# A convolution's residual addition on ScalarE and GpSimd in place of VectorE

## What was changed

The additions leave VectorE: ScalarE copies the turned half from its bank to a new tile `conv_tm`, and GpSimd adds that to the tiles. Only the second half of the last image keeps its addition on VectorE. The tile statistics stay on VectorE and move to steps 3 and 11 of the next image. TensorE's next turn into the bank waits for the copy, not for the addition. In the last stage `stored` becomes one semaphore and `scattered` eight.

```diff
+            conv_tm = [sb(f"conv_tm{h}", [P, CT, P], scope=ph) for h in range(HALF)]
...
-            T0_AT = (15, 6)
+            OUT_AT = (15, 5)
+            T0_AT = (16, 7)
+            STATS_AT = (3, 11)
...
                         def turn_back(n, h):
                             w(pe, "conv_kept", HALF * n + h + 1)
-                            w(pe, "t0", HALF * n + h)
+                            w(pe, "conv_out", HALF * n + h)
...
+                        def turned_out(n, h):
+                            w(act, "conv_turned", HALF * n + h + 1)
+                            w(act, "t0", HALF * (n - 1) + h + 1)
+                            act.activation(conv_tm[h][:, :, :], backb[:, :].rearrange("p (j c) -> p j c", c=P), ACT.Copy).then_inc(S["conv_out"], 1)
...
+                            if g == OUT_AT[0] and has(0):
+                                turned_out(n, 0)
+                            if g == OUT_AT[1] and has(-1) and not (isinstance(n, int) and n == BATCH):
+                                turned_out(n - 1, 1)
...
+                        def t0(n, h):
+                            w(pool, "conv_out", HALF * n + h + 1)
+                            tiles = tok[:, bass.ds(n * BT + h * CT, CT), :]
+                            pool.tensor_tensor(tiles, tiles, conv_tm[h][:, :, :], ALU.add).then_inc(S["t0"], 1)
...
+                            if g == T0_AT[0] and has(0):
+                                t0(n, 0)
+                            if g == T0_AT[1] and has(-1) and not (isinstance(n, int) and n == BATCH):
+                                t0(n - 1, 1)
...
-                        def t0(n, h):
+                        def t0_last(n, h):
                             w(dve, "conv_turned", HALF * n + h + 1)
+                            w(dve, "t0", HALF * n + h)
                             tiles = tok[:, bass.ds(n * BT + h * CT, CT), :]
                             dve.tensor_tensor(tiles, backb[:, :].rearrange("p (j c) -> p j c", c=P), tiles, ALU.add).then_inc(S["t0"], 1)
...
-                            if g == T0_AT[0] and has(0):
-                                t0(n, 0)
-                            if g == T0_AT[1] and has(-1):
-                                t0(n - 1, 1)
-                            if g == T0_AT[0] + 1 and has(0):
-                                w(dve, "t0", HALF * n + 1)
-                            if g == T0_AT[1] + 1 and has(-1):
-                                w(dve, "t0", HALF * n)
+                            if g == T0_AT[1] and has(-1) and isinstance(n, int) and n == BATCH:
+                                t0_last(n - 1, 1)
+                            for h in range(HALF):
+                                if g == STATS_AT[h] and has(-1):
+                                    w(dve, "t0", HALF * (n - 1) + h + 1)
...
-                            if g == T0_AT[0] + 1 and has(0):
-                                for j in range(CT):
-                                    t0_stats(n, 0, j)
-                            if g == T0_AT[1] + 1 and has(-1):
-                                for j in range(CT):
-                                    t0_stats(n - 1, 1, j)
+                            for h in range(HALF):
+                                if g == STATS_AT[h] and has(-1):
+                                    for j in range(CT):
+                                        t0_stats(n - 1, h, j)
...
-            stored = [sem(f"stored{r}", ph) for r in range(YR)]
+            stored = sem("stored", ph)
...
-            scattered = [sem(f"scattered{r}", ph) for r in range(RY)]
+            RS = 8
+            scattered = [sem(f"scattered{r}", ph) for r in range(RS)]
...
-                            pool.wait_ge(scattered[(n - FREE) % RY], 16 * ((n - FREE) // RY + 1))
+                            pool.wait_ge(scattered[(n - FREE) % RS], 16 * ((n - FREE) // RS + 1))
```

More of the change, by code:

```diff
@@ L243, in conv_attn_moe @@
                   "reduced", "redu_high", "redu_ready", "taps", "products", "rounds",
-                  "conv_kept", "conv_turned", "t0", "sel_loaded")}
+                  "conv_kept", "conv_turned", "conv_out", "t0", "sel_loaded")}
             x_loaded = [sem(f"x_loaded{s}", ph) for s in range(2)]
             TURN_AT = (13, 4)
-            T0_AT = (15, 6)
+            OUT_AT = (15, 5)
+            T0_AT = (16, 7)
+            STATS_AT = (3, 11)
             CHAIN = 6
@@ L1838, in all_scattered @@
                     def all_scattered(slots):
-                        for r in range(RY):
-                            sp.wait_ge(scattered[r], 16 * len(range(r, slots, RY)))
+                        for r in range(RS):
+                            sp.wait_ge(scattered[r], 16 * len(range(r, slots, RS)))
                     def load(c):
@@ L1848, in store @@
                         sp.wait_ge(S["both"], c + 1)
-                        sp.dma_start(out_t[:, c * CT:(c + 1) * CT, :], tok[:, c * CT:(c + 1) * CT, :]).then_inc(stored[c % YR], 16)
+                        sp.dma_start(out_t[:, c * CT:(c + 1) * CT, :], tok[:, c * CT:(c + 1) * CT, :]).then_inc(stored, 16)
                     all_dispatched(FIRST)
@@ L1877, in _ @@
                         store(c)
-                    for r in range(YR):
-                        sp.wait_ge(stored[r], 16 * len(range(r, CHUNKS, YR)))
+                    sp.wait_ge(stored, 16 * CHUNKS)
                 @block.gpsimd
@@ L1886, in scatter @@
                         pool.indirect_dma_start(mixed, bass.IndirectOffsetOnAxis(sidx[n % RY][:, :], 0), yt[n % RY][:, :], None
-                                                ).then_inc(scattered[n % RY], 16)
+                                                ).then_inc(scattered[n % RS], 16)
                         if n >= FREE:
-                            pool.wait_ge(scattered[(n - FREE) % RY], 16 * ((n - FREE) // RY + 1))
+                            pool.wait_ge(scattered[(n - FREE) % RS], 16 * ((n - FREE) // RS + 1))
                             pool.sem_inc(S["y_free"], 1)
@@ L1909, in _ @@
                                 add(t // CT)
-                    for r in range(RY):
-                        pool.wait_ge(scattered[r], 16 * len(range(r, SLOTS, RY)))
+                    for r in range(RS):
+                        pool.wait_ge(scattered[r], 16 * len(range(r, SLOTS, RS)))
                     for c in range(EARLY - 1, CHUNKS):
@@ L2005, in store @@
                         act.wait_ge(S["both"], c + 1)
-                        act.dma_start(out_t[:, c * CT:(c + 1) * CT, :], tok[:, c * CT:(c + 1) * CT, :]).then_inc(stored[c % YR], 16)
+                        act.dma_start(out_t[:, c * CT:(c + 1) * CT, :], tok[:, c * CT:(c + 1) * CT, :]).then_inc(stored, 16)
                     act.preload_act_table(ACT.Silu)
@@ L2026, in _ @@
                         store(c)
-                    for r in range(YR):
-                        act.wait_ge(stored[r], 16 * len(range(r, CHUNKS, YR)))
+                    act.wait_ge(stored, 16 * CHUNKS)
                 @block.vector
```

## The computation

```python
def _L0_conv_ref(x, W1, b1, W2, b2):      # K = 3, G = 8 groups of 16 channels
    wgt = jnp.einsum('bhwc,cd->bhwd', x, W1) + b1
    wgt = jnp.einsum('bhwd,de->bhwe', wgt, W2) + b2
    ...
    out = jnp.einsum('bgokhw,bgckhw->bgchw', wgt, out)   # 9 taps times shifted pixels, summed
    ...
x = x + _L0_conv_ref(_gn(x), ...)          # _gn: group normalisation
t = _to_tokens(x)
t = t + _L1_attn_ref(_ln_t(t), ...)        # _ln_t: needs mean and variance of each token of x
t = t + _L1_ffn_ref(_ln_t(t), ...)
```

## Baseline

| | |
|---|---|
| time, median of 3 (lowest to highest) | 895.41 us (894.57 to 895.7) |
| profiled execution, and its span | 894.97 us, 893.1 us |
| busy over the span: PE, DVE, ACT, POOL | 85%, 67%, 51%, 55% |
| from 41 to 174 us: PE, DVE, ACT, POOL | 115.55, 116.84, 38.59, 15.17 us of 133.00 |
| one image, from 100.00 to 118.47 us | 18.47 us |
| turn of the next image on TensorE (L356) ends | 116.87 us (115.83 + 1.04) |
| additions L595 | 16, 681 ns each |
| granted clock of TensorE, 41 to 174 us | 1.00 |

### Its profile

The page is one execution under the profiler, slowest core; times in us unless marked ns, Lnnn a source line. Parts: engine busy times, 40 slices in busy tenths (PEclk is TensorE's granted clock), DMA queues, the critical chain, the costliest instruction groups (busy, mean ns, idle before and its releaser), DMA issues. The chain is left out here.

```text
span 893.1 us, 20361 instructions
## 1 busy us (share of the span) xinstructions
PE 759.7 (85%) x5338; PEld 645.8 (72%) x5338; DVE 596.6 (67%) x1975; ACT 459.0 (51%) x1287; POOL 492.7 (55%) x577
## 2 busy tenths in 40 slices
PE   4888998547988888958999997399999999999990
PEld 3333333246988888946898886389999999999990
DVE  5799888765667777741477677346666666688882
ACT  3233342046666666626766655145555555576661
POOL 1111121044677788866348887557777764466663
PEclk9899999978899999977999998589999999999995
DMA  6010000040000000000201111144333332356644
GB/s 181 28 46 23 23 0 0 1 125 1 2 1 1 2 1 1 2 0 1 64 23 46 43 47 54 33 117 102 85 88 88 86 85 64 91 161 172 178 146 126
DMA packets 60040, 52.23 MB, mean 58 GB/s; under 512 B 9548, under 2 KB 53284, under 8 KB 59940
## 3 DMA queue, kind: packets, MB, share of 16 engines
q1 hardware_dynamic: 49856, 32.96, 14.1%
q0 software_dynamic: 8448, 17.45, 5.8%
q10 hardware_dynamic: 1636, 0.60, 0.2%
HBM read 28.29 MB, written 22.69 MB: 57 GB/s over the span
## 5 line engine op out<-in xcount | busy, mean ns | idle before, releaser
L1886 POOL DMA_INDIRECT mixed<-yt,sidx x136 | 131.0, 963 | 86.6 <-ACT yt L2019 52.2
L1273 POOL DMA_INDIRECT xs<-hx,didx x128 | 124.4, 972 | 42.1 <-issue 31.7
L1961 PE MATMUL bank<-w2T,hmt 128*128 (+1 forms) x816 | 113.7, 275 | 0.0
L626 DVE TENSOR_TENSOR res<-bank,norm 128x512 f32<-128x512 f32 x144 | 95.1, 685 | 19.6 <-PE bank L378 17.8
L1961 PEld LDWEIGHTS bank<-w2T,hmt 128*128 128x128 f32 (+1 forms) x816 | 101.7, 191 | 0.2
L2041 DVE TENSOR_TENSOR hm<-bank,sl 128x342 f32<-128x342 f32 x136 | 69.9, 514 | 39.6 <-ACT sl L1986 35.2
L476 POOL TENSOR_TENSOR redu<-redu_full,redu 32x512 fp32r<-32x512 f32 x16 | 20.2, 1276 | 129.7 <-ACT redu L448 129.7
L2035 DVE TENSOR_TENSOR xl<-bank,xh 128x128 fp32r<-128x128 f32 x136 | 39.5, 290 | 58.4 <-ACT xh L1981 58.2
L378 PEld LDWEIGHTS bank<-redu,w_taps 128*128 128x128 f32 x144 | 24.8, 190 | 73.5 <-DVE res L626 44.9
L378 PE MATMUL bank<-redu,w_taps 128*128 128x512 f32 x144 | 63.2, 478 | 15.8 <-DVE res L626 14.1
L1986 ACT ACTIVATE sl<-bank 128x342 f32<-128x342 f32 x136 | 62.1, 457 | 16.7 <-PE bank L1943 5.6
(11 more groups left out here) (296 smaller groups left out, 2080.4 us busy)
## 6 DMA issues: line engine op xcount, KB each, us to landing
xg<-xs SPq DMA_DIRECT2D x136, 65.0 KB
res<-mixed SPq DMA_DIRECT2D x16, 512.0 KB, 4.2
stage<-in_x SPq DMA_DIRECT2D x8, 512.0 KB, 4.0
out<-tok SPq DMA_DIRECT2D x14, 256.0 KB, 4.3
mixed<-yt,sidx POOLq DMA_INDIRECT x136, 3.1
xs<-hx,didx POOLq DMA_INDIRECT x128
res<-in_L_ffn_w SPq DMA_DIRECT2D x1, 1364.0 KB, 6.4
raw<-in_L_ffn_w SPq DMA_DIRECT2D x8, 128.0 KB
```

The costliest lines, as they stand in the source:

```text
L626: dve.tensor_tensor(prod[t].rearrange("p (h w) -> p h w", w=SIDE), tapb[g % TB][:, :].rearrange("p (h w) -> p h w", w=SIDE), norm[s][:, 16 ...
L1273: pool.indirect_dma_start(xs, bass.IndirectOffsetOnAxis(didx[b % NX][:, j, k:k + 1], 0), hx[b % NX][:, j, :], None).then_inc(dispatched[b ...
L1886: pool.indirect_dma_start(mixed, bass.IndirectOffsetOnAxis(sidx[n % RY][:, :], 0), yt[n % RY][:, :], None).then_inc(scattered[n % RY], 16)
L1961: ins = pe.matmul(yb[n % 2][:, 0:P], hmt[n % 2][0:m, k, :], w2T[0:m, c], start=(k == 0), stop=(k == len(HT) - 1))
```

## A guess before measuring

VectorE was taken to bound one half of each convolution image and TensorE the other. Per image 0.6 + 0.3 - 0.2 = 0.7 us, over seven images 4.9 us, gave 890.5 us, range 886.5 to 894.5.

## On the chip

The kernel now needs 1.4% more time.

The changed kernel takes 909.09 us (median of 6, 904.98 to 910.61) against 895.56 us (median of 6, 894.57 to 898.36). The ratio is 1.0139, with a 95% interval from 1.0113 to 1.0165. The forecast was 890.5 us.

The account below looks back on a forecast made before the run.

Parts of the forecast that it names:

- The first move costs nothing: Convolution, VectorE's queue: moving tile statistics from step 7 to step 3 was put at no cost.
- the addition of step 6 comes off whole, 0.6 us: Convolution, the half of each image bound by VectorE: removing this addition from VectorE saves its full 0.6 us.
- the 0.3 us expected at the end of the other half: TensorE's half of each image: removing step 15's addition returns only the image statistics' lateness, about 0.3 us.
- So the tail doesn't change: End of the convolution: the last half image stays on VectorE, so its tail keeps its time.
- The cost of step 11: Convolution: statistics moved from step 16 stand ahead of products TensorE's full half waits on, estimated 0.2 us per image.
- The strongest way to a slower kernel: GpSimd's additions hold up VectorE's reads and writes: 18 us cost, less 5 gained, giving 908 us; chance of slower 0.08.

## Looking back

### Why the prediction was wrong

**The main cause** is the move of four tile statistics to step 3 of the next image. They take 0.78 us of VectorE's queue ahead of the group normalisation's chain of small operations, on whose channel variances TensorE waits; all its later work in the image follows that matmul in order. It started 4.86 us into an image before and 5.57 us now. That delay and the falls of TensorE's clock behind it are 9.0 of the 10.3 us by which the convolution grew: with the statistics of step 3 put at step 7 it took 132.7 in place of 141.7 us, and the kernel 898.78 in place of 909.09 us. Moving the statistics alone, with the additions left on VectorE, made the kernel take 904.98 us; moving the additions alone made it 898.56 us. The forecast was 890.5 us.

**"The first move costs nothing" was the step that failed.** The prediction counted four statistics for four statistics on VectorE, and did not ask what stands behind each place. At step 7 they had filled a wait: with them gone, VectorE waits 0.41 us for a tap there. Step 3 is ahead of the one result that TensorE waits for. The price was 0.40 us for each image at the full clock (18.47 us with the statistics at steps 7 and 11, 18.87 at 3 and 11), since 0.31 of the 0.71 us is given back at a later wait. That is 2.4 us over the convolution (135.1 - 132.7, both with no fall of the clock).

**The fall of the clock was not in the prediction at all, and is the larger part.** With the delay, TensorE is busy 2.67 to 2.75 in place of 3.34 of 4.40 us around steps 3 to 5. In two images of the profiled execution its clock went from 2.4 to 1.2 GHz there, between or behind two waits of 0.65 and of 0.43 to 0.49 us; a group of eight matmuls then took 1.93 in place of 1.06 us. Three matmuls put into these waits brought the busy time to 3.40 us, kept the clock at 1.00, and took 6.6 us off: 902.49 us, though the delay was still there. So of the 10.3 us that the convolution grew in the profile, 6.6 are the clock. The other 3.7 are 2.4 for step 3 and 1.6 for step 11, less 0.3 for the additions. The Trainium skill, page "TensorE: Matmul & The Clock Gate", section "A second HAM failure mode: psum-queue depth-cycling", tells of a kernel in which frequent micro-idles between groups of matmuls make the clock switch back and forth; this trace agrees, with waits of 0.65 and 0.43 us around the fall.

**That the addition of step 6 comes off whole, 0.6 us, was wrong too.** VectorE was busy 8.92 of 9.30 us in that half, but a share of busy time doesn't say that each operation bounds the next. The product behind the addition could start only when its tap was there: 6.70 us into the image with the addition and 6.70 us without it, with 0.52 us of waiting in its place. Of the 0.3 us expected at the end of the other half, 0.14 us per image came (18.46 to 18.32 us). The additions alone are thus worth about 0.14 us per image, and not 0.9.

**"So the tail doesn't change" did not hold either.** From the last image's statistics to the end of the convolution it took 39.09 us before, 39.55 with the additions moved and the statistics at steps 7 and 16, 40.36 with them at 7 and 11, and 40.76 with all of the change and the clock kept up by filler matmuls. In the kernel with 7 and 16, four more statistics stand behind the last addition. So the moved additions won 0.3 us over the convolution (131.4 to 131.1 us), as the tail took back most of their gain.

**The cost of step 11**, estimated at 0.2 us per image, held: an image at the full clock took 18.47 us with the statistics at step 11 and 18.32 us with them at step 16. Over the convolution it was 1.6 us, half of it in the tail.

**The strongest way to a slower kernel was the wrong one, and that its 908 us came close was chance.** It had GpSimd's additions hold up VectorE. A product took 686 ns after and 685 ns before, and the convolution with only the additions moved took 131.1 us against 131.4 us.

**Open** are some 3 us in the kernels with the additions moved, the changed one included. They took 720.2 to 723.3 us behind the convolution, against 717.0 to 718.4 us in the three without. A clock fall in the attention stage goes with it; whether it is the cause is not shown. The merged semaphores alone made 894.89 us and aren't it. Eleven more instructions ahead of the attention took away a wait for issue and a slow stretch on VectorE beside GpSimd, but not the time (899.73 us).

### What to carry to other kernels

Work of an engine that looks full may still stand in waits: before something is taken off or moved, find what the next instruction behind it waits for, at the old place and at the new one. A place in a queue is dear when a chain stands behind it that another engine waits for, even if the moved work is less than what was removed. Where TensorE's waits grow, look at the granted clock behind them, since the loss there can be larger than the waits themselves: here 6.6 against 2.4 us.

### What the runs showed of the hardware

- TensorE's clock fell to 1.2 GHz in or behind two waits of 0.64 or 0.65 and of 0.43 to 0.49 us. The same waits stood in each of the last six images, and not all had a fall: the changed kernel had it in two, the kernel with the statistics alone in four.
- A fall cost 2.6 us where the image was otherwise alike (21.44 against 18.84 us), 4.0 us in the last image (44.77 us to the end of the convolution, against 40.76 with the clock kept up), and 1.6 us each in the kernel with the statistics alone (20.4 against 18.84 us).
- Matmuls whose result nobody reads made the kernel faster by 6.6 us, as they kept the clock up.
- ScalarE's copies and GpSimd's 1.26 us additions beside VectorE's products left these at 686 ns each, against 685 before.
